# One-hot matrices of a routing list, made per column instead of in one wide operation

### What is the reference?

```python
xn = _layernorm(x, axis=-1)
...
logits = jax.nn.relu(xf @ Wr1 + br1) @ Wr2 + br2
gates = jax.nn.softmax(logits, axis=-1)
tg, ti = jax.lax.top_k(gates, K)              # K = 2 of E = 8
tg = jax.nn.softmax(tg / K, axis=-1)
out = jax.nn.silu(xf @ Ws1 + bs1) @ Ws2 + bs2
for e in range(E):
    h = jax.nn.silu(xf @ We1[e] + be1[e]) @ We2[e] + be2[e]
    w = jnp.sum(tg * (ti == e), axis=-1)
    out = out + w[:, None] * h
...
x = x + attn(xn, ...) + ffn(xn, ...)
```

### Which lines change?

Columns and rows of the one-hots are made by one operation for each of the 16 columns of choices of a block: the constant row `iota` is compared with a number per partition, and for the columns the result is multiplied by a second number per partition in the same pass. `prow`, `pcol` and `tok` become f32 for that, and the semaphore between comparison and product goes. In the block's order the product, which stood behind `chunks`, is now ahead of it with the comparison.

```diff
--- before.py
+++ after.py
@@ -170,9 +170,9 @@
         assert at[0] <= 8 * 2 * CHUNK
         at[0] = 8 * 2 * CHUNK
         oh = carve([4 * TB, P + COLS], f16)
-        prow, pcol = carve([NG * 2], f16), carve([NG * 2], f16)
+        prow, pcol = carve([NG * 2], f32), carve([NG * 2], f32)
         iota_p, iota_c = carve([P], f16), carve([COLS], f16)
-        tok = carve([NG * 2], f16)
+        tok = carve([NG * 2], f32)
         sm = carve([12, NG], f32)
         cum = carve([4, 2 * E], f32)
         iota_j, ej = carve([NT, E], f32, 1), carve([2, NT], f32, 1)
@@ -218,7 +218,7 @@
         n_ps, n_d, den_d, z_d = sem("num_product"), sem("attended"), sem("den_done"), sem("z_done")
         chain, rexp, dif_d, cx_d = sem("route_step"), sem("route_exp"), sem("route_dif"), sem("chosen_done")
         rank_d, rank_read, route_d = sem("rank_done"), sem("rank_read"), sem("route_done")
-        eq_d, oh_d, tab_ps, list_d = sem("columns_compared"), sem("one_hots_done"), sem("list_product"), sem("list_done")
+        oh_d, tab_ps, list_d = sem("one_hots_done"), sem("list_product"), sem("list_done")
         xT_st, xs_in, xg_in = sem2("xT_stored"), sem2("shared_rows_in"), sem2("tile_rows_in")
         idx_d, tr3_d, xt_d = sem("gather_rows_done"), sem("tile_transposed"), sem("tile_T_done")
         up_ps, h_d, h_hi, h_lo = sem("up_product"), sem("silu_done"), sem("hidden_hi_done"), sem("hidden_lo_done")
@@ -935,22 +935,19 @@
                 V.tensor_tensor(pcol, pint[:, 1, :], pint[:, 2, :], ALU.add).then_inc(route_d, 1)
 
 
-            def ramp(r, n):
-                return r.rearrange("p (a n) -> p a n", a=1).to_broadcast([P, 4 * TB, n])
-
-            def pairs(v, m, n):
-                return v[:, ds(m * (4 * TB), 4 * TB)].rearrange("p (k a) -> p k a", a=1).to_broadcast([P, 4 * TB, n])
-
-            def columns_equal(m):
+            def columns(m):
+
                 dve.wait_ge(tab_ps, m + 1)
-                V.tensor_tensor(oh[:, :, P:], ramp(iota_c, COLS), pairs(pcol, m, COLS), ALU.is_equal).then_inc(eq_d, 1)
-
-            def columns_rows(m):
-                dve.wait_ge(eq_d, m + 1)
-                V.tensor_tensor(oh[:, :, P:], oh[:, :, P:], pairs(tok, m, COLS), ALU.mult).then_inc(oh_d, 1)
-
-            def partitions_equal(m):
-                V.tensor_tensor(oh[:, :, 0:P], ramp(iota_p, P), pairs(prow, m, P), ALU.is_equal).then_inc(oh_d, 1)
+                for k in range(4 * TB):
+                    at = m * (4 * TB) + k
+                    ins = V.tensor_scalar(oh[:, k, P:], iota_c, pcol[:, at:at + 1], tok[:, at:at + 1], ALU.is_equal, ALU.mult)
+                ins.then_inc(oh_d, 1)
+
+            def rows(m):
+                for k in range(4 * TB):
+                    at = m * (4 * TB) + k
+                    ins = V.tensor_scalar(oh[:, k, 0:P], iota_p, prow[:, at:at + 1], None, ALU.is_equal)
+                ins.then_inc(oh_d, 1)
 
 
             def h_parts(J, q):
@@ -984,14 +981,13 @@
 
                 J = g * 2 + q
                 h_parts(J + 1, 1 - q)
-                columns_equal(m)
+                columns(m)
                 chunks(J)
-                columns_rows(m)
                 if last:
-                    partitions_equal(m)
+                    rows(m)
                 shared_out(J, q, g)
                 if not last:
-                    partitions_equal(m)
+                    rows(m)
 
             def list_rows():
```

### What does the profiler show before the change?

One profiled execution on the slowest core, in us unless ns is written; L12 is line 12 of the kernel. 1 busy time (PEld: TensorE's weight loads), 2 busy tenths in 40 slices (PEclk: granted clock), 3 DMA queues, 4 the chain that ended last, 5 costly groups with the idle time before them and its releaser, 6 DMA issues. The chain is left out here.

```text
span 772.8 us, 20976 instructions
## 1 busy us (share of the span) xinstructions
PE 740.4 (96%) x6881; PEld 645.5 (84%) x6882; DVE 391.9 (51%) x746; ACT 447.0 (58%) x875; POOL 224.1 (29%) x333
## 2 busy tenths in 40 slices
PE   5999999799888999999999999999999999998996
PEld 3877777698677999989998999899998999886885
DVE  5788885588996333223322333233323332227777
ACT  3777676478645666555655566556655565444442
POOL 3000000110004244454444444445345442231110
PEclk9999999999998999999999999999999999999999
DMA  6477765475545111111111111111111111318774
GB/s 251 136 224 251 232 217 191 138 245 151 194 139 168 61 48 48 48 48 52 43 48 54 48 41 48 54 48 47 48 48 48 48 48 35 110 52 263 233 214 157
DMA packets 37199, 88.37 MB, mean 114 GB/s; under 512 B 5520, under 2 KB 13840, under 8 KB 37040
## 3 DMA queue, kind: packets, MB, share of 16 engines
q1 hardware_dynamic: 24016, 46.25, 17.9%
q0 software_dynamic: 13152, 41.69, 17.5%
HBM read 58.83 MB, written 29.10 MB: 114 GB/s over the span
## 5 line engine op out<-in xcount | busy, mean ns | idle before, releaser
L634 ACT ACTIVATE hidden<-bank,b_columns 128x256 f32<-128x256 f32 x440 | 183.9, 471 | 229.8 <-PE bank L1254 226.4
L1254 PE MATMUL bank<-tile_rows_T,expert_weights 128*128 128x256 f16 x2640 | 303.4, 276 | 4.6 <-DMA tile_rows_T<-rows_T_scratch 3.8
L1277 PE MATMUL bank<-expert_weights,hidden_parts 128*128 (+1 forms) x2640 | 297.0, 273 | 1.2 <-DVE hidden_parts L960 1.2
L1254 PEld LDWEIGHTS bank<-tile_rows_T,expert_weights 128*128 (+1 forms) x2640 | 260.8, 99 | 37.9 <-issue 5.1
L1277 PEld LDWEIGHTS bank<-expert_weights,hidden_parts 128*128 128x128 f16 x2640 | 256.5, 98 | 30.5 <-DVE hidden_parts L960 1.5
L960 DVE SCALAR_TENSOR_TENSOR hidden_parts<-hidden,hidden_parts 128x512 f16<-128x512 f32 x220 | 145.9, 689 | 196.4 <-ACT hidden_parts L639 187.8
L639 ACT ACTIVATE hidden_parts<-hidden 128x512 f16<-128x512 f32 x220 | 132.6, 631 | 0.0
L466 POOL DMA_INDIRECT expert_out_scratch<-y_rows,scatter_rows x78 | 85.9, 1101 | 65.4 <-POOL scatter_rows L462 52.1
L450 POOL DMA_INDIRECT tile_rows<-rows_scratch,gather_rows x78 | 78.4, 1006 | 46.7 <-POOL gather_rows L445 32.9
L967 DVE SCALAR_TENSOR_TENSOR y_rows<-bank,b_rows 128x512 f32<-128x512 f32 x39 | 27.0, 691 | 119.5 <-PE bank L1277 116.9
L506 ACT ACTIVATE expert_weights<-weight_stage 128x1024 f32 (+1 forms) x38 | 39.9, 1056 | 25.9 <-DMA weight_stage<-in_wts 15.2
(11 more groups left out here) (147 smaller groups left out, 465.6 us busy)
## 6 DMA issues: line engine op xcount, KB each, us to landing
weight_stage<-in_wts POOLq DMA_DIRECT2D x20, 512.0 KB, 4.7
expert_weights<-in_x SPq DMA_DIRECT2D x16, 512.0 KB, 5.2
weight_stage<-in_wts SPq DMA_DIRECT2D x16, 512.0 KB, 4.4
rows_scratch<-normed_parts SPq DMA_DIRECT2D x8, 512.0 KB, 2.9
rows_T_scratch<-normed_T SPq DMA_DIRECT2D x8, 512.0 KB, 6.5
base_scratch<-expert_weights SPq DMA_DIRECT2D x8, 512.0 KB, 3.4
tile_rows_T<-rows_T_scratch SPq DMA_DIRECT2D x16, 256.0 KB, 4.7
weight_stage<-base_scratch SPq DMA_DIRECT2D x16, 256.0 KB, 4.9
```

Source lines behind the costliest of these rows:

```text
L634: ins = A(hb[:, k, i * TILE:(i + 1) * TILE], bank[UP_B[k]][:, i * TILE:(i + 1) * TILE], ACT.Silu, bias=b1s[:, ds(eb + (2 * k + i), 1)], sc ...
L1254: ins = mm(bank[UP_B[k]][:, i * TILE:(i + 1) * TILE], Wt[:, ds(e4 + c, 1), a, col:col + P].rearrange("p a n -> p (a n)"), xt[:, q, 2 * m + ...
L1277: ins = mm(bank[Y_B[q]][:, h * C:(h + 1) * C], hs[:, q, a, i, h * P:(h + 1) * P], Wt[:, ds(e4 + (2 + i // 4), 1), m, i % 4 * C:(i % 4 + 1) ...
```

### What were the times without the change?

| what | value |
|---|---|
| time, median of 3 | 773.42 us (773.09 to 774.53) |
| profiled execution: time, span | 774.54 us, 772.8 us |
| TensorE, VectorE, ScalarE, GpSimd busy | 740.4, 391.9, 447.0, 224.1 us |
| VectorE busy in 190 to 202, 202 to 213, 213 to 224, 224 to 236 us | 11.86 of 12, 11.00 of 11, 10.13 of 11, 10.51 of 12 us |
| TensorE busy in the same | 8.93, 10.45, 11.00, 7.22 us |
| granted clock in the same | 1.00, 0.84, 1.00, 0.89 |
| starts of list products 1 to 4 on TensorE | 202.56, 215.22, 226.27, 234.39 us |
| ends of the third operation of blocks 1 to 4 on VectorE | 202.50, about 213, 223.88, 234.34 us |
| single-input VectorE operation over 4 elements: start, and start of the next | 110.95, 111.02 us |

### Faster or slower?

New time over old: 1.0057, so slower.

In the first series the change took 779.03 us (median of 5 runs, 777.14 to 779.47) against 773.42 us before (5 runs, 773.09 to 776.2): a ratio of 1.0057, 95% interval 1.0035 to 1.0078. In a second series on another occasion it took 777.74 us (10 runs) against 774.69 us (19 runs): 1.0042, interval 1.0027 to 1.0058. The ratio is that of the means: 778.51 against 774.13 us in the first series, 777.80 against 774.50 us in the second, so 4.4 and 3.3 us. The intervals (2.7 to 6.0 and 2.1 to 4.5 us) both lie above zero, so the kernel is slower, by some 3 to 5 us; the two series do not fix it closer.

A forecast was written before the change was run, and what follows sets the result against it. VectorE was taken to bound the stretch from 190 to 236 us; 1.05 to 1.9 us more per block, twice on the path, gave 2.1 to 3.8 us, plus a little for TensorE's clock: 776.0 us, range 772.0 to 779.0.

The forecast's parts named there:

- direction: Whole kernel: slower by over 0.2%, chance 0.66; within 0.2% 0.16, faster by over 0.2% 0.18.
- main mechanism: From 190 to 236 us VectorE bounds the kernel; small operations lengthen its one-hot work, for which TensorE waits before two products.
- Price of a small operation: One-hots on VectorE: 0.21 us per column operation, 0.165 per row operation, 6.0 us a block, 1.05 more than before.
- The guess that an f16 element costs half: Small one-hot operations on VectorE: f16 elements at half the roughly 0.5 ns of the one-input kind.
- The strongest case on the other side: Numbers read under the running operation: about 0.1 us each, block 3.3 us, total 769.5 us; faster by over 0.2% given 0.18.
- The forecast's upper case: One-hots on VectorE: if f16 is no quicker than f32, 6.9 us a block, 1.9 more; 3.8 us on the path.
- Twice on the path, in the middle absorbed: Extra block time counts in first and last blocks, 2.1 to 3.8 us; middle ones absorb it, VectorE some 2.4 us ahead.
- "A little" for TensorE's clock: After TensorE's two waits: a little more time because TensorE cools longer; no size of its own given.
- the work of two blocks: First and last blocks on VectorE: 1.05 us more each, the 2.1 us lower end of the added path time.
- both waits: TensorE before first and last list products, 2.39 and 4.78 us: the same matmuls ran slower after both; 16 took 1.22 us.

### Why was the prediction right in its direction and main mechanism, and where it was mis-sized?

**The main cause.** VectorE paces the stretch from 192 us, where it begins the split of hidden values ahead of the first block, to the last list product, and the change gives it more to do there. A block of one-hots held VectorE for 4.95 us as three wide operations and for 5.99 us as 32 small ones, four times over: 4.16 us. VectorE had waits of only 1.60 us in this stretch to pay from. When TensorE is given matmuls of no use in its two waits, which keeps its clock up, VectorE never waits, and the stretch takes 44.57 us against 42.18 before: 2.4 us more. In the change itself it took 45.75 us, 3.57 more (45.49 and 3.31 in a second profile), and VectorE still waited for 1.09 us, because TensorE ran the up product behind the first list product (48 matmuls) at a lower clock for longer. What comes behind the last list product follows at nearly the same distance: the first transposes of gathered rows start 11.1 to 11.3 us after it in every kernel run. The measured loss is 4.4 us between the means of one series and 3.3 us in the other (5.6 and 3.1 us between the medians); the stretch accounts for 3.3 to 3.6.

**Price of a small operation: right.** It was forecast that an operation over 78 elements with two numbers per partition costs 0.21 us and one over 128 with one number 0.165, because each number per partition costs about 0.055 us on top of the start; in all 6.0 us a block. Measured: 0.21, 0.16, and 5.99 us. With 8 of each form run by themselves, two, one and no number per partition gave 0.211, 0.151 and 0.091 us at 78 elements. The guess that an f16 element costs half of the 0.5 ns of an f32 one came out too: 50 elements more took 0.011 us more, 0.22 ns each. So of a block's 5.99 us some 2.8 (48 numbers at 0.05 to 0.06) go into reading the numbers; with constants in their place the same 32 operations would hold VectorE for about 16 x 0.091 + 16 x 0.11 = 3.2 us (an estimate from that run), less than the wide ones. The strongest case on the other side, 0.1 us an operation, was the true price of an operation without such numbers. The forecast's upper case, f16 elements as dear as f32 ones, was added up wrongly: its own terms give about 6.7 us a block and not 6.9, so 3.5 us for two blocks and not 3.8.

The Trainium skill, VectorE: DVE Perf Modes, section "The TRN2 errata", says that a fixed latency per instruction makes "a single large tile" pay once and many small tiles pay each. The trace agrees: at 0.22 ns an element, the elements account for 0.017 of the 0.091 us of an operation over 78 f16 elements.

**Twice on the path, in the middle absorbed: nearly right.** It was said that TensorE stands still before the first and the last product only, and the middle blocks have 2.4 us in hand. With the middle blocks alone made small the stretch grew by 0.31 us; with the first and last alone by 3.13 us. But what absorbed them were VectorE's own waits of 1.60 us, not the 2.4 us that it seemed to be ahead. With the middle blocks small those waits were used up, products 2 and 3 came every 11.25 us at VectorE's pace, and the last wait grew from 4.78 to 6.26 us. In the change the third block is no longer absorbed in full: VectorE goes from it to the fourth without waiting for the third product, and 0.2 us of its 1.04 reach the last product.

**"A little" for TensorE's clock: the term that was mis-sized.** Of its 2.6 us in all, the forecast had 2.1 us for the work of two blocks, which leaves half a microsecond for everything else. The first wait is followed by a stretch at a lower granted clock (0.84 between 202 and 213 us before, 0.69 after; the two levels are 1.2 and 2.4 GHz). With the wait at 3.44 us the up product behind it took 7.57 to 7.83 us in three kernels, where it had taken 6.57 before: 1.0 to 1.3 us, which VectorE then waits for the next product. With the first and last block alone made small, that was 1.05 us of the 3.13. With 58 and 120 matmuls put on TensorE in its two waits the up product took 5.40 us and the stretch was 0.9 us shorter than in the change of the same series. This part is shown in the traces of the stretch alone. In the time of the whole kernel it is not shown, since the kernel with the added matmuls took as long as the change (777.66 and 777.74 us), and an equal up product far behind the stretch takes 6.74 to 8.33 us from one kernel to the next.

**The clock after the last wait: costs next to nothing.** The forecast counted both waits. Behind the last one the matmuls do run slower, 1.22 and 5.10 us instead of 0.73 and 2.78, but before the change they did so too (1.22 and 5.07), and they lie beside the gather. The gathered rows have landed 10.9 to 11.2 us after the last list product in every kernel; TensorE's own work at the low clock ends 10.8 to 11.2 us after it. So the low clock costs 0.3 us at most there, and with the clock held up TensorE only waited 2.54 us for the rows. The two ways happen to be of one length in this kernel.

**The order** of product and chunks, not priced in the forecast, is worth nothing that could be seen: moved alone it gave a ratio of 1.0005 (0.9985 to 1.0024) and a stretch 0.10 us longer.

**The size.** Forecast 776.0 us, 2.6 us above the time before. The first series measured 779.03 us, 0.03 us above the range's upper end of 779.0; the second 3.1 us above before. The forecast thus came near because the price of the work was right; the low clock and the third block, 1.2 to 1.5 us together, were in it only as half a microsecond. What is left open: 0.5 us before the stretch and 0.5 behind it in the first profile, where the code is the same but for the type of three small buffers. The second profile has 0.4 and -0.2, and other kernels start the stretch up to 1.0 us earlier than before did, so this looks like scatter between executions; it was not tested.

### What carries over to other kernels?

Price a VectorE operation by the distance between starts, in three parts: the start, each number per partition, and the elements; here 0.075, 0.06 and (for 78 of f16) 0.02 us. Splitting one broadcast `tensor_tensor` into 16 `tensor_scalar` then pays only if the time saved on elements outweighs 16 starts and 16 or 32 numbers. To find what extra work on an engine costs, add up that engine's own waits over the stretch that it paces: this is all the slack there is, and it can grow or shrink with the engine that is waited for, and a consumer that "finds the result ready" may only be late itself. A quicker engine behind the wait gains nothing where a gather that takes as long runs beside it.

### What did the runs show of the hardware that was not expected?

- The same wait of TensorE can be followed by either clock: 2.39 and 2.40 us before the first list product were followed by an up product of 6.57 us in one kernel and 5.40 us in another (granted clock 0.84 and 1.00 between 202 and 213 us); near 707 us, waits of 3.72 to 4.86 us by 6.74 to 8.33 us, and the longest wait by the shortest. A microsecond of difference between single executions can come from this alone.
- The gather of rows had its first part landed 4.3 to 4.8 us after its issue in six kernels and 6.0 us after it in the one that kept TensorE busy; the cause is open.
- Reading a number per partition as f16 costs as much as reading it as f32: the 16 column operations took 3.47 to 3.48 us with f16 numbers and 3.47 to 3.48 us with f32. The Trainium skill, DVE: scalar operands, raw-bit mode, write accounting and state across instructions, section "Scalar operands", says the same of a bf16 scale. The change's move of three buffers to f32 was not needed for speed.
